# A graph layer with attention and routed experts: who splits the expert weights, in what order the early queries run, and in how many passes the expert bias is multiplied

## What was changed

1. GpSimd no longer splits expert weights. A new step `W b k` stands in the order for block k of expert b: ScalarE makes `hi` (after the load of the expert), VectorE makes `lo`. Four of them stand between the first slab's `L` and `P` steps, two around the last `P`, one after `R`, six between the `s` steps of slab 0, six between the first experts of slab 0.
2. `ADDED`, the number of quads that the graph products of a slab wait for, is counted from the destinations plus 3 quads (19, 35, 50, 66, 78, 89, 98 for the seven slabs) where it was the number of quads ahead in the order, less one (62, 73, 90, 97, 97, 97, 98). The places of the quads in the order are nearly the same.
3. The bias product `B` takes rounded numbers in one pass: `b3` and the gates are stacked as 18 rows (hi, lo and hi against hi, hi and lo). VectorE prepares the rows of `b3` once, behind the last `w` step, and writes the gates in three copies in `s3`. A zeroing of a large tile on VectorE and one on GpSimd go.
4. The queries of group 1 stand ahead of the `N` steps of group 0 instead of between the `H` steps.

```diff
-        yield from of("* Q2 Q3 * A0 A1 T0 A2 T1 M0 * A3 T2 M1 A4 T3 M2 * T4 M3 M4 * S * * N0 N1 N2 N3 N4", 0, None)
+        yield from of("* Q2 Q3 * A0 A1 T0 A2 T1 M0 * A3 T2 M1 A4 T3 M2 * T4 M3 M4 * S", 0, None)
+        yield from of("Q0 * Q1 Q2 * Q3", 1, None)
+        yield from of("* N0 N1 N2 N3 N4", 0, None)
...
-        yield from of("H0 J0 H1 J1 * H2 J2 H3 J3 L0 H4 H5 L1 * H6 L2 H7 L3 P0 L4 P1 * X0 X1 P2 X2 X3 P3 r P4 R l s0 e0 s1 * "
-                      "s2 e1 s3", None, NG - 1)
+        yield from of("H0 J0 H1 J1 * H2 J2 H3 J3 L0 H4 H5 W00 L1 * H6 W01 L2 H7 W02 L3 P0 W10 L4 P1 * X0 X1 P2 X2 X3 P3 "
+                      "r W11 P4 R W12 l s0 e0 s1 * W20 W21 W22 s2 e1 W30 W31 W32 s3", None, NG - 1)
...
+                    if s == 0 and not at and e in (1, 2):
+                        for k in range(3):
+                            yield ("W", 3 + e, k)
...
-        return NQ if s == NS - 1 else min(NQ, -(-last * E // (N * QE)) + 5)
+        return NQ if s == NS - 1 else min(NQ, -(-last * E // (N * QE)) + 3)
...
-    ADDED = [NQ if s == NS - 1 else max(quads_before(("J", s, 0)) - 1, 0) for s in range(NS)]
+    ADDED = [quads_needed(s) for s in range(NS)]
...
-                for _ in range(2):
-                    b, k = divmod(split, 3)
-                    if b < NX and q >= SPLIT_AFTER[b]:
-                        pool.wait_ge(s_ew[b], 48)
...
-                        nc.gpsimd.tensor_copy(hi, whole).then_inc(s_hi, 1)
-                        pool.wait_ge(s_hi, split + 1)
-                        nc.gpsimd.tensor_tensor(out=lo, in0=whole, in1=hi.bitcast(F32), op=ALU.subtract
-                                                ).then_inc(s_split, 1)
...
+                elif kind == "W":
+                    _, b, k = step
+                    act.wait_ge(s_ew[b], 48)
+                    nc.scalar.copy(ew_sb[b][:, k, 0, :, :], ew_raw[b][:, k, 1, :, :]).then_inc(s_hi, 1)
...
+                elif kind == "W":
+                    _, b, k = step
+                    dve.wait_ge(s_hi, 3 * b + k + 1)
+                    nc.vector.tensor_tensor(out=ew_sb[b][:, k, 1, :, :], in0=ew_raw[b][:, k, 1, :, :],
+                                            in1=ew_sb[b][:, k, 0, :, :].bitcast(F32), op=ALU.subtract).then_inc(s_split, 1)
...
-                    nc.tensor.matmul(bank[0:TR, 0:D], gates_col[:, t * TR:(t + 1) * TR], b3_sb[:, :], start=True, stop=True
+                    pe.wait_ge(s_b3, 1)
+                    nc.tensor.matmul(bank[0:TR, 0:D], gates_col[:, t * TR:(t + 1) * TR], b3_hl[:, :], start=True, stop=True
...
-                        nc.vector.tensor_tensor(out=gate_pad[0:TR, 0:n, 0:NX], in0=o1, in1=o2, op=ALU.add
-                                                ).then_inc(s_gate, 1)
-                        ln.wait()
+                        ln.link(nc.vector.tensor_tensor(out=gate_hi[:, 0:n, :], in0=o1, in1=o2, op=ALU.add))
+                        pad = gate_pad[0:TR, 0:n * 3 * NX].rearrange("p (t k e) -> p t k e", t=n, k=3)
+                        hi = gate_hi[:, 0:n, :].bitcast(F32)
+                        nc.vector.tensor_copy(pad[:, :, 0, :], hi)
+                        nc.vector.tensor_copy(pad[:, :, 1, :], hi)
+                        ln.link(nc.vector.tensor_tensor(out=pad[:, :, 2, :], in0=gates_all[:, t0:t0 + n, :], in1=hi,
+                                                        op=ALU.subtract))
```

More of the change, by code:

```diff
@@ L233, in with_quads @@
             if step[0] == "J" and step[2] == 0:
-                while q < quads_needed(step[1]):
+                while q < min(quads_needed(step[1]) + 1, NQ):
+                    t = max(t, landed()) + COST["G"]
                     yield ("G", q)
-                    q, t = q + 1, max(t, 43.0 + 5.05 * (q + 1) + 4.5) + COST["G"]
+                    q += 1
                 if q == NQ and step[1] == NS - 1:
@@ L243, in with_quads, with quads_before @@
             t += cost(step)
+    def quads_before(step, order):
+        return sum(1 for other in order[:order.index(step)] if other[0] == "G")
     ORDER = tuple(with_quads())
@@ L284, in gps_layer_kernel @@
         held[bank] = step
-    def quads_before(step):
-        return sum(1 for other in ORDER[:ORDER.index(step)] if other[0] == "G")
-    ADDED = [NQ if s == NS - 1 else max(quads_before(("J", s, 0)) - 1, 0) for s in range(NS)]
+    ADDED = [quads_needed(s) for s in range(NS)]
+    assert all(ADDED[s] < quads_before(("J", s, 0), ORDER) for s in range(NS - 1))
     REACHED = tuple((lo, hi, (SLABS[s][0] + SLABS[s][1]) * TR if s >= 0 else 0)
                     for s, lo, hi in zip(range(-1, NS), [0] + ADDED, ADDED + [NQ]) if hi > lo)
-    FREED_BY = (("T", NG - 1, TG - 1), ("N", NG - 1, TG - 1), ("H", NG - 1, 2 * H1 - 1), ("H", NG - 1, 2 * H1 - 1),
-                ("H", NG - 1, 2 * H1 - 1), ("R", NG - 1, 0))
-    SPLIT_AFTER = [quads_before(step) + 1 for step in FREED_BY]
-    assert max(SPLIT_AFTER) + NX < NQ
     ADDED_BEFORE, latest = {}, {}
@@ L552, in _ @@
             sp.dma_start(rw1_raw[:, 1, :, :], chunked(rw1)).then_inc(s_rw1, 16)
-            sp.wait_ge(s_ident, 3)
             for t, w in ((ws_sb[:, :, :], chunked(w_self_t)), (wn_sb[:, :, :], chunked(w_neigh_t)),
-                         (rb1_sb[:, :], rb1c), (rw2_sb[:, :], rw2), (b3_sb[0:NX, :], eb3),
+                         (rb1_sb[:, :], rb1c), (rw2_sb[:, :], rw2), *((b3_raw[k * NX:(k + 1) * NX, :], eb3) for k in range(3)),
                          (eb_sb[:, 0, :, :], eb1c), (eb_sb[:, 1, :, :], eb2c)):
@@ L842, in _ @@
                     n = tile_of(s, t)
-                    pe.wait_ge(s_wffn, 16 * 7)
+                    pe.wait_ge(s_wffn, 16 * 9)
                     pe.wait_ge(s_add, ADDED[s])
@@ L877, in _ @@
                     for t in range(SLABS[s][1]):
-                        last = nc.tensor.transpose(bank[:, t * TR:(t + 1) * TR], gate_pad[0:TR, t, :], ident[0:TR, 0:TR])
+                        last = nc.tensor.transpose(bank[0:3 * NX, t * TR:(t + 1) * TR], gate_pad[0:TR, t * 3 * NX:(t + 1) * 3 * NX],
+                                                   ident[0:TR, 0:TR])
                     last.then_inc(s_mm["g"], 1)
@@ L1020, in _ @@
                     n = SLABS[s][1] * TR
-                    nc.scalar.copy(gates_col[:, 0:n], bank[:, 0:n]).then_inc(s_ev["g"], 1)
+                    nc.scalar.copy(gates_col[:, 0:n], bank[0:3 * NX, 0:n]).then_inc(s_ev["g"], 1)
                 elif kind == "E":
```

41 lines of the change are left out of this document (28 added, 13 removed).

## The computation

```
xn  = layernorm(x)
gnn = xn @ w_self.T + segment_sum(edge_w * xn[src], dst) @ w_neigh.T ; divided by its row norm
Q,K = elu(xn @ Wq) + 1, elu(xn @ Wk) + 1 ; v = xn @ Wv        # linear attention, 8 heads
msg = layernorm((Q @ KV) * Z @ Wm) * g1 + b1
mix = xn + layernorm(relu([xn, msg] @ W1) @ W2) * g2 + b2
x   = x + gnn + mix
f   = layernorm(x) ; top 2 of 6 experts by a small router, softmax of the two = gates
out = x + sum over e of gate_e * (relu(relu(f @ w1_e + b1_e) @ w2_e + b2_e) @ w3_e + b3_e)
```

## Where the time went without the edit

| | us |
|---|---|
| median of 3 runs (lowest to highest) | 928.89 (927.23 to 930.26) |
| profiled execution, whole | 927.5 |
| span of its instructions | 925.3 |
| TensorE busy | 808.1 (87% of the span) |
| VectorE busy | 522.6 (56%) |
| GpSimd busy | 437.1 (47%, all of it in the first 590 us) |
| ScalarE busy | 384.2 (42%) |
| mean granted clock of TensorE | 0.968 of full speed |

### Profiler output for the unedited kernel

How to read it: one execution, slowest core, us unless ns; L and a number is a source line. 1 busy time by engine, 2 the same in 40 slices (tenths; PEclk the granted TensorE clock), 3 DMA queues, 4 the chain that set the end, 5 groups by cost and what they waited for, 6 DMA issues and landing times.

```text
span 925.3 us, 14209 instructions
## 1 busy us (share of the span) xinstructions
PE 808.1 (87%) x4677; PEld 618.9 (67%) x4677; DVE 522.6 (56%) x1740; ACT 384.2 (42%) x882; POOL 437.1 (47%) x453
## 2 busy tenths in 40 slices
PE   2597797999999999788578999989999999898996
PEld 1254454675766657556456677778888888888896
DVE  6554354355464555536746764755755855657644
ACT  1343243334333423222043544455555455455563
POOL 3487777577777777787887777500000000000000
PEclk9999897999999999899779999999999999999999
DMA  8723753233333334425223334200001001000000
GB/s 191 234 85 91 255 154 105 78 105 103 104 103 107 103 106 122 126 72 183 88 84 106 102 103 146 77 1 23 18 1 40 1 1 39 1 19 1 2 16 17
DMA packets 41059, 76.69 MB, mean 83 GB/s; under 512 B 8279, under 2 KB 26359, under 8 KB 40988
## 3 DMA queue, kind: packets, MB, share of 16 engines
q0 software_dynamic: 18816, 51.41, 19.2%
q1 hardware_dynamic: 21824, 23.77, 8.8%
q10 hardware_dynamic: 348, 0.60, 0.3%
HBM read 66.15 MB, written 9.60 MB: 82 GB/s over the span
## 4 chain that ended last, share of the span: by engine, by line
PE 56%; POOL 16%; DVE 14%; issue 7%; DMA 4%; ACT 2%; SPq 1%; ACTq 0%; DVEq 0%; POOLq 0%
POOL msg L650 12%; PE ps_row L720 12%; PE ps_big L720 11%; PE ps_big L816 7%; PE ps_agg L728 4%; PE ps_agg L833 4%; PE ps_row L823 4%; DVE h_hl L1344 3%; POOL ew_hl L667 2%; PE ps_big L772 2%; PE ps_row L797 2%; PE ps_tr L850 2%; DMA msg<-xn_rows,srcT 2%; PE ps_agg L720 2%; PE ps_att L850 1%
## 5 line engine op out<-in xcount | busy, mean ns | idle before, releaser
L650 POOL DMA_INDIRECT msg<-xn_rows,srcT x392 | 386.2, 985 | 133.3 <-issue 114.9
L1344 DVE TENSOR_TENSOR h_hl<-h_whole,h_hl 128x500 fp32r<-128x500 f32 (+1 forms) x168 | 100.5, 621 | 76.6 <-ACT h_whole L1027 57.0
L720 PE MATMUL ps_row<-ew_hl,h_hl 128*125 128x256 f32 x900 | 122.8, 290 | 14.2 <-DVE h_hl L1344 14.1
L720 PEld LDWEIGHTS ps_row<-ew_hl,h_hl 128*125 128x125 f32 x900 | 113.9, 188 | 26.2 <-issue 22.5
L1026 ACT ACTIVATE h_hl<-ps_big,eb_sb 128x500 fp32r<-128x500 f32 (+1 forms) x146 | 93.7, 642 | 86.2 <-PE ps_big L720 80.6
L720 PE MATMUL ps_big<-h_hl,ew_hl 128*128 128x500 f32 (+1 forms) x504 | 112.1, 371 | 3.5 <-DVE h_hl L1344 3.5
L720 PEld LDWEIGHTS ps_big<-h_hl,ew_hl 128*128 128x128 f32 x504 | 89.6, 188 | 15.3 <-issue 5.6
L833 PE MATMUL ps_agg<-msg,onehot 128*32 128x256 f32 x784 | 64.1, 399 | 33.4 <-DMA msg<-xn_rows,srcT 33.1
L1027 ACT ACTIVATE h_whole<-ps_big,eb_sb 128x500 f32<-128x500 f32 (+1 forms) x146 | 92.8, 635 | 0.0
L720 PE MATMUL ps_big<-x_hl,ew_hl 128*128 128x500 f32 (+1 forms) x372 | 90.4, 392 | 0.3
L1352 DVE SCALAR_TENSOR_TENSOR resid<-ps_row,gates_all,resid 125x256 f32<-125x256 f32 x150 | 72.3, 482 | 28.7 <-PE ps_row L720 25.1
(11 more groups left out here) (230 smaller groups left out, 1138.3 us busy)
## 6 DMA issues: line engine op xcount, KB each, us to landing
msg<-xn_rows,srcT POOLq DMA_INDIRECT x392
ew_raw<-in_ew SPq DMA_DIRECT2D x18, 256.0 KB, 4.2
xn_columns<-xnT SPq DMA_DIRECT2D x5, 625.0 KB, 11.0
resid<-in_x SPq DMA_DIRECT2D x5, 560.0 KB
out_rows<-resid SPq DMA_DIRECT2D x4, 500.0 KB
xn_rows<-xn_rows SPq DMA_DIRECT2D x3, 560.0 KB
xn_slab<-xn_columns SPq DMA_DIRECT2D x3, 500.0 KB, 4.2
xn_slab<-xn_columns SPq DMA_DIRECT2D x3, 375.0 KB, 3.6
```

What stands on the lines that cost most here:

```text
L650: nc.gpsimd.indirect_dma_start(out=msg[:, place, :], out_offset=None, in_=xn_dram[:, :], in_offset=bass.IndirectOffsetOnAxis(ap=srcT[:, q ...
L720: last = nc.tensor.matmul(out, w, x, start=(k == 0), stop=(k == len(steps) - 1))
L1344: nc.vector.tensor_tensor(out=hl[:, 1, m, 0:w], in0=whole[:, 1, m, 0:w], in1=hl[:, 0, m, 0:w].bitcast(F32), op=ALU.subtract).then_inc(lo, 1)
```

## A guess before measuring

TensorE's work was taken to bound most of the span, with late gathers stalling 350 to 490 us. Terms -27.8 + 3.7 - 2 = -26.1 against 927.5 gave 901.4; with 1.4 for the median, 903 us, range 893 to 914.

## On the chip

The kernel now needs 2.8% less time.

| | before | after |
|---|---|---|
| median of the runs (lowest to highest), us | 928.06 (926.10 to 930.26) | 901.97 (900.89 to 902.51) |
| ratio, 95% interval | | 0.9717 [0.9692, 0.9742] |
| profiled execution / its span, us | 927.5 / 925.3 | 901.8 / 899.7 |
| TensorE / VectorE / ScalarE / GpSimd busy, us | 808.1 / 522.6 / 384.2 / 437.1 | 799.8 / 520.1 / 392.5 / 404.4 |
| mean granted clock | 0.968 | 0.978 |

The account below looks back on a forecast made before the run.

Parts of the forecast that it names:

- What bounds the kernel: TensorE's own work fills most slices; sizeable gains must come from slices 15 to 20 (350 to 490 us) and 150.
- Queries moved, -5.7: End of group 0's attention: queries and two quads fill TensorE's hole, half clock goes; -5.7 us, bounds -3.3 and -8.
- Quad 61, -10.4, and -18.0 at the `H` step: Gathers earlier without GpSimd's splits and ring wait: quad 61 gains 10.4 us, the `H` step of 415.61 gains 18.0.
- To the last `P`, -21.3: From 415.61 to the last `rowC` statistics: a further -3.3 us of some 5.7, total -21.3, statistics at 423.7.
- the rival of clock and queue: TensorE stays at half clock around 425 to 450 and VectorE's additions are not hidden; 908 to 914 us, chance 0.24.
- VectorE's chain, 21.5: Statistics to second `h_hl` stays at 21.5 us; slab 1's graph products run inside it; second layer at 445.2, -29.5.
- Later edits, +3.7 and -2, with +1.7 of clock: Six subtractions between slab 0's experts cost +3.7 us, one-pass bias gives -2, half clock before the second layer +1.7.
- Signs: Expected trace marks: gather waits from 360 to 480 from some 20 us to under 3, second layer at 445 to 448.
- The new long wait between 400 and 450: Named beforehand as a sign that the prediction is wrong: a new long wait of TensorE there.
- the gathers were not the cause: Slab normalization on VectorE binds from 390 on; only waits at 376 and 470 and queries count; 914 to 925, 0.05.
- the change does nothing: Rival needing GpSimd to have been ahead all along; no change, chance 0.02.
- The slower rival: VectorE's subtractions and denser work slow gathers from 1.25 to over 1.55 us; 930 to 935 us, chance 0.03.

Follow-up runs that it names:

- the run with 99 fills: Changed kernel plus 99 fills of a scratch tile on GpSimd, reading nothing, at the quads of the old splits: 919.00 us, ratio 0.9906.
- the run with the late pieces: Changed kernel with the six subtractions of weight pieces 2 and 3 moved out of VectorE's chain, behind slab 1's first projections: 896.94 us, ratio 0.9662.
- the run with 126 fills: Changed kernel plus 126 fills of a scratch tile on GpSimd, reading nothing, at the quads of the old splits: 931.03 us, ratio 1.0033.
- the run with the spread queries: Changed kernel with the last two query steps of group 1 between the `N` steps of group 0, not ahead of them: 902.61 us, ratio 0.9715.

## Review

### Why the prediction came out as it did

- **What bounds the kernel.** The low slices of the earlier trace rows are the 17th to the 22nd, 370 to 509 us, and not 15 to 20. No term was taken from them.
- **Queries moved, -5.7.** This term was too large. The `N` steps stood at 157.51, put at 156.4; the attention ahead had ended 1.4 us late (149.76 for 148.33), so the distance was right. That their `H` steps return to the full clock was wrong (2.84 us again), and this was 2.4 of the term. The first attention step of group 1 came 1.0 earlier, 2.4 with the late start taken off. Undone, the move costs 7.4, and the reason is the one given second: GpSimd's wait of 5.98. It was at work in the term for quad 61.
- **Quad 61, -10.4, and -18.0 at the `H` step.** Measured -8.0 and -15.7, each with the 1.4 of the late start in it. Right, short by about 1.
- **To the last `P`, -21.3.** This step failed. The statistics came at 428.19, -16.85; of the 3.3 promised in this stretch only 1.1 came. The `X` steps wait 1.68 us for VectorE and then run at the lower clock (the eight matmuls of `P` at 416.93 took 3.21 us, those at 421.57 took 1.89), as the rival of clock and queue had it.
- **VectorE's chain, 21.5.** Its own terms (21.8, less 5, plus 4.3, 0.6 and 0.3) add up to 22.0. Measured 20.6, by two sizes that were off: the stretch that went was some 7 us and not 5, and what was added 5.9 and not 5.2 (ScalarE's copies cost a wait of 0.78 and not 0.3). The graph products did move into the chain, and the second layer started at 448.97, put at 445.2: -25.8 for -29.5. The shortfall of 3.7 is 1.4 at the start, 0.9 at the quads and 2.2 before the last `P`, less what the chain was shorter.
- **Later edits, +3.7 and -2, with +1.7 of clock.** The sum +3.4 was a miss too, the other way. From the second layer to the end the changed kernel lost only 0.2 (-25.8 to -25.6 of the span). The waits for `h_hl` at two third layers, where pieces 4 and 5 are split, grew by 1.37 and 0.83, so 2.2 in place of 3.7. The bias alone gave 2.5, within the noise. The clock took nothing net: the second layer ran low (4.20 us), but the third layer at 465.33 ran at full clock (3.19 us, 4.60 before).
- **Signs.** TensorE's waits for gathers from 360 to 480 fell from 22.4 us to 0.4, the graph products moved, and the five multiplications took 2.07 us, as said. The second layer missed its 445 to 448 by 1.0. The mean clock from 360 to 440 is 0.96, but it was 0.91 before, so a mark of 0.9 told nothing. The new long wait between 400 and 450 did appear, 5.26 us at 437.70; the path that was forecast had TensorE idle there, so it belongs to VectorE's chain and not to an unforeseen bound.
- **Rivals.** That the gathers were not the cause, and that the change does nothing, are excluded by the run with 99 fills: GpSimd's time alone brings 17.0 us back. The slower rival had a real effect, far too small. From 350 us on, 42 of the changed kernel's gathers run beside a two-input subtraction of VectorE (`ew_hl` or `h_hl`), and 15 of them took more than 1.05 us, up to 1.47; of the 114 others 5 did, up to 1.17. The mean gather rose only from 985 to 992 ns. Of the contention the other way: five multiplications with two inputs took 3.31 us beside GpSimd's copies and subtractions and 2.07 beside its fills. The Trainium skill, "SBUF — State Buffer", section "SBUF: two separate sides", says that a VectorE instruction with two SBUF inputs holds the ports it shares with GpSimd only against a GpSimd instruction that reads SBUF. The runs agree, 3.31 us against 2.07.

What stays open is the start. The same step of the attention of group 0 stands at 137.32 before, 138.75 after and 136.46 in the run with the late pieces, whose code is the same as the changed kernel's up to there; the run with 126 fills has it at 134.59, and the others lie from 137.3 to 139.0. This is a spread of single profiles, and no part of the change is shown to cause it.

### What to carry to other kernels

Look for the engine that never pauses, even when its busy share is under half: GpSimd shows 45% here, over the whole span, and issues without a pause for 400 us, because the 0.30 us between gathers isn't counted as busy. TensorE waited for it until 368 us in the changed kernel. Take off it what another engine does in its idle time, and remove its waits for free buffers by moving a consumer earlier; then ask what now ends the wait, since here it was VectorE's chain, and six subtractions moved out of that chain gave 5 more. And ask what an earlier engine starts earlier: in the run with the spread queries the weight loads moved into the landing of a quad, and the gain was gone.

### What the runs showed of the hardware

- The same split costs GpSimd 1.97 us and ScalarE with VectorE 0.62 + 0.69.
- GpSimd's copies and subtractions stretch VectorE's operations beside them (five two-input multiplications 3.31 us for 2.07, a one-input comparison 1.32 for 0.24). Beside its fills the multiplications took 2.07.
- Gathers stretch now and then beside VectorE's two-input subtractions: 15 of 42 took over 1.05 us, against 5 of 114 others.
- A quad's rows land 2.9 us after the start of its last gather, and 5.07 and 6.74 us after it while weight loads filled the DMA engines.
- Work added to GpSimd costs about half of itself while there is room for it and all of it afterwards: 17.0 us for the first 34.7, then 12.0 for 10.2.
- The clock moves a stretch by a microsecond or two with no work moved near it: two third layers of 24 matmuls took 3.19 and 3.20 us in the changed kernel and 4.45 and 4.59 in the run with the spread queries, although the same work stood just ahead of them.
